# Attention steps of a linear-attention kernel run one q/k group further behind the group that makes their k

**Trace summary.** How to read it: one execution, slowest core, us unless ns; L and a number is a source line. 1 busy time by engine, 2 the same in 40 slices (tenths; PEclk the granted TensorE clock), 3 DMA queues, 4 the chain that set the end, 5 groups by cost and what they waited for, 6 DMA issues and landing times.

```text
span 2508.1 us, 38029 instructions; the slowest of 8 cores (2455.6 to 2508.1 us)
## 1 busy us (share of the span) xinstructions
PE 2397.4 (96%) x12618; PEld 1144.3 (46%) x12618; DVE 1168.0 (47%) x2448; ACT 698.8 (28%) x1241; POOL 245.1 (10%) x452
## 2 busy tenths in 40 slices
PE   5998999999999999998999999999999999999998
PEld 3444444444444444543444444554444445554443
DVE  6134766555521454554552144555554135554443
ACT  4144545223300343421220133441221024442000
POOL 1100000011111000011120000001111100000110
PEclk9999999999999999999999999999999999999999
DMA  8997877897755655569985554557998555555652
GB/s 213 209 208 173 171 174 169 187 214 201 177 102 88 97 91 96 102 160 213 212 173 106 94 93 91 113 104 182 228 183 164 91 105 99 101 103 113 161 158 73
DMA packets 264477, 363.31 MB, mean 145 GB/s; under 512 B 184416, under 2 KB 184416, under 8 KB 256096
## 3 DMA queue, kind: packets, MB, share of 16 engines
q0 software_dynamic: 56320, 201.36, 40.6%
q1 hardware_dynamic: 188672, 125.87, 22.8%
q10 hardware_dynamic: 19296, 33.66, 5.4%
HBM read 411.14 MB, written 41.94 MB: 181 GB/s over the span
## 4 chain that ended last, share of the span: by engine, by line
PE 73%; DMA 20%; DVE 4%; issue 2%; SPq 1%; ACT 0%; DVEq 0%; ACTq 0%; POOL 0%; POOLq 0%
PE pj L949 40%; PE pj L963 28%; DMA ktok<-kh 7%; DMA y<-xy 6%; DMA xy<-x 4%; DMA wscf<-wpr 2%; DVE bst L682 1%; PE px L991 1%; PE pa L977 1%; DMA ring<-w_v 1%; PE po L1010 1%; PE po L1007 1%; DVE to L853 1%; DVE to L858 1%; SPq L367 0%
## 5 line engine op out<-in xcount | busy, mean ns | idle before, releaser
L949 PE MATMUL pj<-ring,big 128*128 128x512 bf16 x6144 | 1351.0, 382 | 36.7 <-DVE to L853 27.2
L949 PEld LDWEIGHTS pj<-ring,big 128*128 128x128 bf16 x6144 | 601.8, 98 | 768.6 <-issue 65.8
L963 PE MATMUL pj<-big,ring 128*128 128x512 bf16 x4096 | 935.8, 383 | 0.0
L963 PEld LDWEIGHTS pj<-big,ring 128*128 128x128 bf16 x4096 | 394.1, 99 | 439.4 <-issue 18.9
L714 DVE TENSOR_TENSOR big<-pj,brow 128x512 bf16<-128x512 f32 x128 | 88.4, 691 | 329.3 <-PE pj L949 329.3
L839 DVE SCALAR_TENSOR_TENSOR tf<-pj,r,c_b 128x512 f32<-128x512 f32 x128 | 94.9, 747 | 175.4 <-PE pj L949 140.5
L533 ACT ACTIVATE ee<-pj,bk 128x512 f32<-128x512 f32 x128 | 88.0, 688 | 261.6 <-PE pj L963 261.6
L533 ACT ACTIVATE ee<-pj,bq 128x512 f32<-128x512 f32 x128 | 88.1, 688 | 259.1 <-PE pj L963 256.3
L564 ACT ACTIVATE sg<-tf 128x512 bf16<-128x512 f32 x128 | 79.2, 630 | 290.1 <-DVE tf L839 262.9
L464 POOL DMA_DIRECT2D ring<-w_qk x128 | 67.8, 544 | 930.4 <-PE pj L963 560.3
L861 DVE TENSOR_TENSOR xy<-to,xy 128x512 f32<-128x512 f32 x128 | 88.6, 692 | 121.6 <-DMA xy<-x 102.6
(11 more groups left out here) (79 smaller groups left out, 1442.0 us busy)
## 6 DMA issues: line engine op xcount, KB each, us to landing
ring<-w_qk POOLq DMA_DIRECT2D x128, 512.0 KB, 10.8
ring<-w_v POOLq DMA_DIRECT2D x64, 512.0 KB, 12.5
stg<-w_f SPq DMA_DIRECT2D x32, 1024.0 KB, 8.3
ring<-wscf POOLq DMA_DIRECT2D x64, 512.0 KB, 7.6
ring<-w_o POOLq DMA_DIRECT2D x64, 512.0 KB, 10.1
xy<-x ACTq DMA_DIRECT2D x128, 256.0 KB, 5.2
y<-xy POOLq DMA_DIRECT2D x128, 256.0 KB, 7.6
xln<-x SPq DMA_DIRECT2D x28, 1024.0 KB, 8.7
```

Source lines behind the costliest of these rows:

```text
L949: last = tensor.matmul(bank[:, :], src(k, m), ring[c % 3][:, k * 512:(k + 1) * 512], start=(k == 0), stop=(k == NT - 1))
L963: last = tensor.matmul(bank[:, :], ring[c % 3][:, base + k * 256:base + k * 256 + 128], x[:, k * T + tok:k * T + tok + 512], start=(k == 0 ...
```

**Starting point.**

| what | before |
|---|---|
| time, median of 3 runs (lowest to highest) | 2493.84 us (2489.82 to 2498.37) |
| the profiled execution's own time | 2509.68 us |
| its span on the slowest core (core 4), and on the fastest (core 7) | 2508.1 us, 2455.6 us |
| mean granted TensorE clock, core 4 and core 7 | 0.985, 0.990 |
| TensorE busy, matmuls | 2397.4 us, 96% of the span |
| VectorE busy, ScalarE busy | 1168.0 us (47%), 698.8 us (28%) |
| chain that ended last, by engine | PE 73%, DMA 20%, DVE 4%, issue 2% |
| `ktok<-kh` in that chain | 7% |
| `ktok<-kh`, x128: us from issue to landing, min/median/max | 2.4/3.5/17.7 |
| `big<-otok` (outputs transposed), x128: the same | 2.4/2.6/15.0 |

**Computes.**

```python
xn = _layernorm(x, axis=-1)
# s: linear attention, 16 heads of 128, chunks of C = 128 tokens
q, k, v = xn @ Wq + bq, xn @ Wk + bk, xn @ Wv + bv
qf, kf = elu(q) + 1.0, elu(k) + 1.0
kv      = einsum('bnchd,bnche->bnhde', kf, vc)      # per chunk
kv_ex   = cumsum(kv, axis=1) - kv
ksum_ex = cumsum(ksum, axis=1) - ksum
A       = tril(einsum('bnchd,bnkhd->bnhck', qf, kf))
out     = (qf @ kv_ex + A @ vc) / (qf @ ksum_ex + A.sum(-1) + EPS)
s = out @ Wo + bo
# g: a linear layer with ternary weights on the normalised xn, then silu
Wq = clip(round(W / mean(abs(W))), -1.0, 1.0)
g = silu((layernorm(xn) * ln_w + ln_b) @ Wq)
return x + s * g
```

**Modification.** The slot of every attention step becomes one later, and the last attention slot with it. The engines' order within a slot, the buffers and the waits stay. Before, `outer` of a head h's first half came in slot 4h+5 and of its second half in slot 4h+7, with k made in slots 4h+2 and 4h+3; now they come in 4h+6 and 4h+8. `outputs` and `scores`, and so VectorE's normalising and masking and the issue of `big<-otok`, move from even slots to odd ones, and the sums of states from odd slots to even ones. The issue of `ktok<-kh` (slots 4h+2 and 4h+3) and the slots of the ternary weights stay.

```diff
-LAST_SLOT = 68
+LAST_SLOT = 69
...
 def slot_units(t):
 
-    hh, r = divmod(t, 4)
+    hh, r = divmod(t - 1, 4)
 
     def head(h, s):
         return (h, s) if 0 <= h < H else None
```

**Effect.** New time over old: 0.9891, so faster.

The changed kernel took 2469.05 us against 2496.11 us for the kernel before, timed beside each other; the ratio is 0.9891 (95% interval 0.9857 to 0.9925), 27 us faster. One slow run of each kernel (2733.64 us after, with a granted clock of 0.87 to 0.96, and 2753.62 us before) is in those medians and not in the ratio.

What follows compares the result with a forecast made beforehand. TensorE's matmuls were taken to bound the kernel; 30 us of waits and 4 us of clock made 34 us, less 6 us: 2493.8 - 28 = 2466 us. The range was 2445 to 2490 us in 8 cases of 10.

Steps and rivals of the forecast that it cites:

- added up 34 us: Slowest core with many waits: 30 us of waits for transposed k gone plus 4 us from TensorE's clock.
- took off 6 us: Taken from the 34 us because the slowest core after the change may be one with fewer waits, leaving 28 us.
- TensorE's matmuls bound the kernel: Matmuls fill 96% of the slowest core's span; the one loss there is 40.6 us in 17 waits for transposed k.
- about three quarters of the waits would go: Sums' step waiting for transposed k: waits of 2.4 us in the mean, 30 us gone on the slowest core.
- two microseconds off the 3.91 us for second halves: About 1 us for VectorE normalising and masking ahead of k, another for transposed outputs queued ahead; net near 2 us.
- the clock would give back 4 us on a core: TensorE runs slower after a long wait, 16 matmuls 5.87 us instead of 3.45 us; 4 us in all.
- nothing had to be paid back: VectorE in the first pass: nothing taken back, though ternary work now shares slots with normalising.
- The other side: Transposed outputs hold k back beyond the slot, VectorE's fuller first-pass slots delay the rest: 20 us more, 2514 us; slower 0.09.

**Why the prediction was right.**

The prediction was 2466 us, in a range of 2445 to 2490 us; the time was 2469.05 us, and the kernel was faster by 1.1%.

The main cause is that TensorE hardly waits for transposed k any more. For each half of a head the step that sums k and v needs k through a transposing DMA. When this DMA is issued 2.2 us after the start of a 2 MB load of weights, as for the second half of every odd head, it takes 11.9 us in place of 2.5 us (medians, passes 2 to 4). TensorE was ready for this k about 15 us after the load's start and had to wait when it landed later. Of the 28.4 us of waits for k per core, 17.4 us were for these halves. Another 7.3 us, all in the first pass, were for first halves of even heads, whose transposes ran later behind the load's start and took 6.0 us. Most waits (85 of 107) were under 3 us, the longest 6.6 us, and one group more before the use, 3.91 us, turned 28.4 us per core into 3.4 us. Two runs bear this out from both sides. With the q/k weight loads cut to a quarter and no step moved, the waits fell to 5.1 us and the ratio to the kernel before was 0.9883, like the change's 0.9891. With k's groups computed ahead of q's, again with no step moved, they were gone and the ratio was 0.9877 (0.9757 to 0.9998).

That 28 us of gain were predicted and 27 us measured is in part luck. On the core that was slowest in both profiled executions, the prediction added up 34 us, and its span fell by 47.3 us. For a slowest core with fewer waits it then took off 6 us, where 20 us were needed: the core that the numbers were read from had the most waits of the eight (40.6 us, mean 28.4 us). The two errors nearly cancel.

Point by point:

- That TensorE's matmuls bound the kernel and that this wait was the loss in reach: right.
- That about three quarters of the waits would go, 30 us on the slowest core: 34.6 us went there, and 88% over the eight cores. Mis-sized is what was taken off the new slack. The prediction took two microseconds off the 3.91 us for second halves, one for VectorE's order and one for the transposed outputs just ahead in the queue. Over the second halves of odd heads in passes 2 to 4 the k was issued 3.25 us after the ring load's start instead of 2.2 us, 1.05 us later for both together, and landed 0.7 us later (14.8 instead of 14.1 us, medians). So about 3.2 us of slack were left, and in these passes no wait.
- That the clock would give back 4 us on a core: the mean granted clock rose from 0.9885 to 0.9918, and TensorE was busy 8.6 us less per core with the same matmuls, 15.8 us less on the slowest core. The mechanism was right, the size half of what came or less. In the kernel before, TensorE waited 5.11 us for k until 199.48 us; the 16 matmuls behind that took 5.87 us, with a granted clock of 0.60 of full speed from 200 to 206 us. In the next 6 us it was 1.00, and 16 matmuls took 3.45 us. The wait in TensorE's timeline of the kernel before (core 4):

```profile
199.48 0.48 PE L991 MATMUL px<-big,ktok 128*128 128x129 bf16 x3 [5.11 <-DMA ktok<-kh]
```

  And the two stretches (window and its length, busy time of each engine, granted clock, DMA share, GB/s):

```profile
200.00:206.00 6.00, 6.00 (x21) 2.24 (x20) 1.76 (x5) 2.52 (x3) 0.00 (x0) 0.60 1.09 320
206.00:212.00 6.00, 6.00 (x41) 3.12 (x38) 3.49 (x11) 3.01 (x6) 0.00 (x0) 1.00 0.43 102
```

- That nothing had to be paid back: a new wait appeared, 3.3 us per core, all in the first pass. It is not due to VectorE, which the prediction had looked at, but to ScalarE. ScalarE takes the sum of absolute weights in the same stream as the copies to `kvb`, the running sums that TensorE's `outputs` step reads, and stands still when the piece of weights has not landed. The timeline of ScalarE on core 7 of the changed kernel:

```profile
191.36 0.30 ACT L545 CAST kvb<-state 128x129 bf16<-128x129 f32 x1
204.15 1.91 ACT L569 ACTIVATE stg<-stg 128x2048 f32<-128x2048 f32 x1 [12.49 <-DMA stg<-w_f]
...
206.06 0.67 ACT L533 ACTIVATE ee<-pj,bk 128x512 f32<-128x512 f32 x1
206.63 0.68 ACT L535 ACTIVATE er<-pj,bk 128x512 f32<-128x512 f32 x1
207.20 0.51 ACT L550 CAST kvb<-ch 128x387 bf16<-128x387 f32 x1
```

  ScalarE waits 12.49 us for a load, and the copy that TensorE's outputs need (L550) comes only behind that piece's two instructions and two of the next k. TensorE waited 4.50 us for it:

```profile
207.96 0.22 PE L1007 MATMUL po<-kvb,qh 128*128 128x129 bf16 x1 [4.50 <-ACT kvb L550]
```

  With k's groups computed first and all steps in their old slots, the kernel had 2.0 us of the same wait, so it isn't due to the new slots alone. With the q/k loads cut to a quarter and the old slots it had none. That the wait lay hidden behind the waits for k in the kernel before is my reading and wasn't tested.
- The other side, that the transposed outputs ahead of k would hold it back by more than a slot: did not happen, k landed 0.7 us later. VectorE's fuller slots in the first pass brought no wait that shows: waits for k there fell from 19.6 to 3.4 us. The way in which this schedule can be made slow is another one. With the attention steps one group later and k's transposes issued one group later as well, the kernel took 4.6% longer than before (102.7 us of waits per core). The delay moved the transposes of odd heads' first halves, for which TensorE was ready 11.4 us after the ring load's start, into that load; all 151 waits of passes 2 to 4 were for these halves. With the ring loads one group later as well the ratio was 1.0049 (0.9967 to 1.0131) and the waits were back at 34.2 us; the ring loads' delay alone left the changed kernel's gain as it was (0.9866, 0.9766 to 0.9966). So slack counted in groups is not what decides these waits. It is the time from the start of the big load to the use of the k that is transposed beside it.

The Trainium skill says on the page "DMA: Bandwidth & Descriptors", section "Issuing engines are not separate DMA queues", that DMAs started by different engines run on the same 16 DMA engines and interleave. The runs fit this: SyncE's transpose took 14.89 us beside GpSimd's 2 MB load, and with the q/k loads cut to a quarter the transposes beside them took 5.0 us instead of 12.1 us (medians).

What stays open: when transposes, ring loads and steps were all one group later, the waits of passes 2 to 4 came back at 15.2 us per core and not at 8.8 us. Those for second halves came back at their old size (5.9 against 6.4 us); those for first halves were more (9.3 against 2.3 us). Of these, 3.2 us were for the last head, beside a load that the edit did not delay. The other 6.2 us were for transposes issued about 1.2 us ahead of the ring load, as before, and why more of them were slow was not settled. Each kernel has one profiled execution, so chance isn't ruled out.

**What to carry to other kernels.**

A short transfer that an engine needs soon should be judged by the slowest that it gets beside the largest regular load, and by where its issue falls in that load's period; the median hides it (3.5 us on the core read here, with 17.7 us at most). A software pipeline step further from its input adds no work on the bounding engine, where the buffers allow it, and gives up to one whole step of slack (3.91 us, of which about 3.2 us were left here for the k beside the load). Before moving a transfer in time, look up which other piece, with an earlier deadline, slides into the load in its place.

**What the hardware showed that was not expected.**

- A transpose that was issued 2 to 10 us after the start of a 2 MB load landed at about the time at which the load did, whenever it was issued. Medians over the eight cores, passes 2 to 4, in us:

| kernel, k transposed | issued after the load's start | took | landed after the load's start |
|---|---|---|---|
| before, second halves of odd heads | 2.2 | 11.9 | 14.1 |
| transposes a group later, first halves of odd heads | 3.05 | 11.3 | 14.2 |
| the change, second halves of odd heads | 3.25 | 11.8 | 14.8 |
| transposes a group later, second halves of odd heads | 6.3 | 8.7 | 14.7 |
| the change with ring loads a group later, first halves of even heads | 10.0 | 5.7 | 15.5 |

  The 2 MB load itself had landed 14.2 us after its start in the kernel before (median). Single transposes spread widely, from 9.3 to 17.2 us in the first row.
- The clock makes such waits dearer than they look. In the run with k's transposes delayed by a group, all waits of TensorE were 70.7 us more per core than in the kernel before, and TensorE was busy 30.0 us longer with the same matmuls (2414.8 against 2384.8 us), with a mean granted clock of 0.9753 in place of 0.9885. The mean span grew by 100.6 us.
